# Mixture-of-experts stage with columns by rank, phases without clearing blocks, and a reordered passage between them

## The chip, the cores and the metric

One core of a Trainium2 chip runs the whole program in one launch. The metric is the device time of an execution in microseconds (us); lower is better.

## The reference

`x` has 8 sequences of 256 tokens of width 256 (2048 tokens), `ctx` the same shape. Four layers follow one another, each added to `x`:

```python
x = x + xattn0(layernorm(x), ctx, ctx)   # 16 heads of 16, no projections
x = x + moe(layernorm(x))                # below
x = x + xattn1(layernorm(x), ctx, ctx)   # causal, with Wq, Wk, Wv, Wo
x = x + sparse_ffn(layernorm(x))         # 16 blocks of 64 hidden units, top 4 of them per token

def moe(x):                              # 64 experts, top 8, hidden width 192
    scores = softmax(x @ gate_w.T)
    topk_w, topk_ids = top_k(scores, 8)
    topk_w = topk_w / topk_w.sum(-1)
    # for every expert e, over the tokens that chose it:
    #   h = silu(x_e @ w_gate[e].T) * (x_e @ w_up[e].T);  out_e = h @ w_down[e].T
    return (out * topk_w).sum(over the 8 experts of a token)
```

So 2048 x 8 = 16384 pairs of a token and an expert are worked on, 256 an expert on the average. How they fall on the experts is known only when the kernel runs.

## The kernel before

**Phases.** The program is a row of phases, each a block in which every engine has its own stream of instructions; a block ends when all engines are through. `prepare` (L151) normalizes and stacks queries and keys. `attention` (L360) runs first as `a0`, in steps of half a sequence, with the class `Route` (L693) as side work: it picks the top 8, writes each token's row (values, weights, places) into a list of its expert in the DRAM tensor `expert_rows` (`k.sorted`; GpSimd's indirect DMA, L935, the "scatter"), projects the keys of the second attention and writes them (`write_keys`), and at the end builds the tables (`make_tables`, L1048). `experts` (L1252) follows, then `attention` as `a1`, which collects the experts' results, and `finish`, with the sparse layer, under the prefix `ff`. After each of the first four phases a block of its own, `sweep` (L82), has SyncE (SP) clear the semaphores that the phase used.

**Lists and columns.** Experts are ordered by how many tokens they got: rank 0 is the fullest. The instructions are fixed when the kernel is built, so each rank has a fixed room: four tiles of 128 tokens for ranks 0 to 3, three for 4 to 31, two for 32 to 63, 164 tiles in all (`RANK_TILES`, L35). `make_tables` fills `orders`: which expert stands at a rank, and where its list begins. What doesn't fit is done by the loop `rest` (L1320) one tile at a time, which is entered where `tiles_left` is above zero and then runs all of its `REST` tiles (its row and weight loads: L1356).

**An expert.** SP loads its rows (L1232: 128 rows of 352 words a tile, 176 KB) into a ring of 3 and its weights (384, 96 and 64 KB) into a ring of 4. Weights, tokens and hidden values are cut into a rounded part and the rest (`high`, `low`), and every product is three matmuls. For expert `q`:

- TensorE: `turn` (transposes of the rows of `q + 1`, up to two tiles a piece, L1402), `gate_up` (three blocks GATE, MIXED, UP of 2 x 3 matmuls over the expert's columns, L1420 to L1422) and `down` of `q - 1` (six matmuls of 256 columns a tile, L1436 to L1438). The order in its stream is GATE of `q`, transposes of `q + 1`, MIXED, second piece of transposes, UP, `down` of `q - 1`.
- ScalarE: rounds the weights (L1483, L1509), the transposed rows (L1493), takes silu of the gate (L1504), rounds `hidden` (L1515) and scales the result of each tile by the token's weight (L1522).
- VectorE: the `low` parts (`gu_low` L1572, `x_low` L1583, `down_low` L1599, `hidden_low` L1604) and the product silu(g) * u (L1591, L1595).
- GpSimd (POOL): sends each result tile to `expert_outs` by an indirect DMA (L1374).

**The passage to the experts.** In `Route`, SP does all of this in one order: a zero write into `expert_rows` in each of the first eight attention steps (`sync`, L866 to L871: unused rows of the lists must be zeros; each writes 1.4 MB and waits for `blank_set` from POOL), behind the loads of that step's stacks of queries and keys (L343); then in `sync_last` (L873) the loads of the first three experts' weights, the key writes, the waits for keys, zeros and scatters, and last the rows of experts 0, 1 and 2. Then the block ends, `sweep` runs, and `experts` begins with its first transposes.

## Time and profile before

| | |
|---|---|
| time before, median of 3 | 1001.37 us (999.73 to 1003.76) |
| the profiled execution: its own time, its span | 1006.82 us, 1005.0 us |
| mean granted clock of TensorE | 0.929 |
| TensorE matmuls busy (`PE`) | 815.5 us, 81% of the span |
| TensorE weight loads busy (`PEld`) | 674.0 us, 67% |
| VectorE busy (`DVE`) | 714.5 us, 71% |
| ScalarE busy (`ACT`) | 592.6 us, 59% |
| GpSimd busy (`POOL`) | 385.1 us, 38% |
| moved by DMA | 195.86 MB, mean 195 GB/s |

The profile is one execution. Busy shares are means over stages with different limits: `prepare` and `a0` take the first 308 us, the experts the time up to about 661 us, `a1` and `finish` the rest. Matmuls are pipelined, so a busy TensorE is not one at its peak. The first column of an order of time is the microsecond from the span's start; an arrow `<-` names what ended an idle time before an instruction.

### The profile page before, as it was taken

Reading aid. Unit: us, or ns where it says so; the run is one execution under the profiler, and the core shown is the slowest. Engines: PE = TensorE matmul, PEld = TensorE weight load, DVE = VectorE, ACT = ScalarE, POOL = GpSimd, SP = SyncE. Lnnn points to the kernel's source line nnn. Section 1 sums busy time; section 2 is a strip of 40 time slices with the busy share of each in tenths; the row PEclk is TensorE's granted clock in tenths of the full one; section 3 lists DMA queues with packets and bytes.
Section 4 is the critical chain, followed back from the end, with each engine's and each line's share of the span. In section 5 each row is a group of like instructions: output and inputs, shape, how many; then the busy total and the mean of one; then the engine's idle time right before and its main releaser. Section 6 shows DMA issues by size and latency. Waiting matters only on the chain. (4 is left out here: it accounts for less than half of the span.)

```text
span 1005.0 us, 20550 instructions
## 1 busy us (share of the span) xinstructions
PE 815.5 (81%) x6421; PEld 674.0 (67%) x6421; DVE 714.5 (71%) x2021; ACT 592.6 (59%) x1279; POOL 385.1 (38%) x388
## 2 busy tenths in 40 slices
PE   1167788876926999999999999924789899899998
PEld 1134454544715899999998888822567677678887
DVE  5767878885734788888889999925876777736533
ACT  3535655564314788888888888832255565654343
POOL 4430267667740455554554444433333500021100
PEclk9999888899866999999999999975799999999999
DMA  7799786644696688888888888654887643200001
GB/s 236 200 279 272 243 266 211 210 144 156 209 299 181 197 258 258 255 257 261 251 255 263 263 269 260 204 207 164 253 228 204 188 111 104 93 1 22 2 21 43
DMA packets 112960, 195.86 MB, mean 195 GB/s; under 512 B 18368, under 2 KB 83264, under 8 KB 110544
## 3 DMA queue, kind: packets, MB, share of 16 engines
q1 hardware_dynamic: 96784, 149.93, 50.1%
q0 software_dynamic: 16064, 44.58, 12.1%
q8 instruction: 53, 0.87, 0.4%
q14 instruction: 59, 0.48, 0.2%
HBM read 121.30 MB, written 72.88 MB: 193 GB/s over the span
## 5 line engine op out<-in xcount | busy, mean ns | idle before, releaser
L1374 POOL DMA_INDIRECT expert_outs<-ex_result,ex_places x164 | 162.4, 990 | 193.0 <-ACT ex_result L1522 109.1
L641 ACT ACTIVATE a_probs<-a_ps 128x512 f32<-128x512 f32 (+1 forms) x256 | 133.1, 539 | 82.2 <-PE a_ps L501 42.4
L935 POOL DMA_INDIRECT expert_rows<-rt_rows,rt_idx x128 | 126.0, 984 | 103.8 <-DVE rt_rows L1035 66.3
L1420 PE MATMUL ex_ps<-ex_x_high,ex_gu_high 128*128 128x256 f32 (+2 forms) x384 | 131.2, 342 | 11.7 <-DVE ex_x_low L1583 10.2
L1422 PE MATMUL ex_ps<-ex_x_high,ex_gu_low 128*128 128x256 f32 (+2 forms) x384 | 121.1, 315 | 0.0
L1421 PE MATMUL ex_ps<-ex_x_low,ex_gu_high 128*128 128x256 f32 (+2 forms) x384 | 120.8, 315 | 0.0
L582 DVE TENSOR_REDUCE a_negmax<-a_ps 128x2 f32<-128x512 f32 x128 | 84.8, 685 | 28.1 <-PE a_ps L484 27.8
L579 DVE TENSOR_REDUCE a_blockmax<-a_ps 128x3 f32<-128x384 f32 x128 | 70.2, 553 | 45.5 <-PE a_ps L487 43.9
L1436 PE MATMUL ex_ps<-ex_down_high,ex_hidden_high 128*128 128x256 f32 x328 | 93.1, 284 | 2.3 <-ACT ex_result L1522 2.2
L1437 PE MATMUL ex_ps<-ex_down_low,ex_hidden_high 128*128 128x256 f32 x328 | 92.6, 282 | 0.0
L1438 PE MATMUL ex_ps<-ex_down_high,ex_hidden_low 128*128 128x256 f32 x328 | 92.5, 282 | 0.0
L1420 PEld LDWEIGHTS ex_ps<-ex_x_high,ex_gu_high 128*128 128x128 f32 x384 | 73.3, 191 | 18.0 <-issue 15.4
L484 PE MATMUL a_ps<-stacked_keys,rows 96*128 96x256 bf16 x256 | 58.3, 319 | 20.5 <-DVE a_negmax L582 7.9
L1402 PE MATMUL ex_ps<-ident,rows 128*128 128x128 f32 x328 | 52.5, 277 | 26.9 <-PEq L84 26.9
L1421 PEld LDWEIGHTS ex_ps<-ex_x_low,ex_gu_high 128*128 128x128 f32 x384 | 73.5, 191 | 0.6
L1422 PEld LDWEIGHTS ex_ps<-ex_x_high,ex_gu_low 128*128 128x128 f32 x384 | 73.0, 190 | 1.2
L1515 ACT CAST ex_hidden_high<-ex_hidden 128x512 fp32r<-128x512 f32 (+2 forms) x64 | 47.5, 742 | 41.2 <-DVE ex_hidden L1595 41.2
L524 PE MATMUL a_ps<-a_probs,a_v_aug 128*32 128x256 f32 (+1 forms) x1024 | 69.5, 394 | 0.0
L1522 ACT ACTIVATE ex_result<-ex_ps,ex_weight 128x256 f32<-128x256 f32 x164 | 67.1, 469 | 2.7 <-PE ex_ps L1438 1.5
L2375 DVE TENSOR_TENSOR ff_hidden_low<-ff_hidden_full,ff_hidden_high 128x512 fp32r<-128x512 f32 x32 | 23.2, 725 | 61.7 <-ACT ff_hidden_high L2338 61.6
L1583 DVE TENSOR_TENSOR ex_x_low<-ex_ps,ex_x_high 128x512 fp32r<-128x512 f32 x96 | 58.8, 613 | 10.6 <-ACT ex_x_high L1493 6.9
L1436 PEld LDWEIGHTS ex_ps<-ex_down_high,ex_hidden_high 128*128 128x128 f32 x328 | 62.5, 191 | 3.3 <-ACT ex_result L1522 1.6
(322 smaller groups left out, 2261.8 us busy)
## 6 DMA issues: line engine op xcount, KB each, us to landing
rows<-expert_rows SPq DMA_DIRECT2D x164, 176.0 KB
w_gu<-in_w_gu_dram SPq DMA_DIRECT2D x64, 384.0 KB
gathered<-expert_outs SPq DMA_DIRECT2D x16, 1024.0 KB, 5.8
expert_rows<-rt_blank SPq DMA_DIRECT2D x8, 1408.0 KB
stacked_keys<-k_stack SPq DMA_DIRECT2D x32, 192.0 KB, 4.3
w_down<-in_w_down_dram SPq DMA_DIRECT2D x64, 96.0 KB
stacked_keys<-k_stack SPq DMA_DIRECT2D x32, 128.0 KB, 4.1
w_down<-in_w_down_dram SPq DMA_DIRECT2D x64, 64.0 KB
```

Of the source, the lines that this page charges most:

```text
L524: last = pe.matmul(outs_dq[VW * r:VW * (r + 1), first:SEQ], v_aug[:, b_par, j, s, :], probs[:, 4 * g + r, j * SEQ:j * SEQ + SEQ - first], ...
L579: nc.vector.tensor_reduce(blockmax[:, u % 2, s, :], ps[:, QK_BANKS[s % 3], 0:cols].rearrange("p (b n) -> p b n", n=P), AX.X, ALU.max, nega ...
L582: nc.vector.tensor_reduce(negmax[:, u % 2, :, s], ps[:, QK_BANKS[s % 3], :].rearrange("p (j n) -> p j n", j=2), AX.X, ALU.max, negate=True ...
L641: nc.scalar.activation(probs[:, s, 0:cols], ps[:, 2 + s % 2, 0:cols], ACT.Exp, scale=scale).then_inc(exped, 1)
L935: nc.gpsimd.indirect_dma_start(k.sorted, bass.IndirectOffsetOnAxis(ap=self.idx[:, 2 * m + j, s:s + 1], axis=0), self.rows[:, m % ROUTE_RIN ...
L1374: nc.gpsimd.indirect_dma_start(k.outs, bass.IndirectOffsetOnAxis(ap=places[:, t:t + 1], axis=0), result[:, t % R], None).then_inc(placed[t ...
L1420: pe.matmul(bank, high, x_high[:, u, c, 0:tokens], start=(c == 0), stop=False)
L1421: pe.matmul(bank, high, x_low[:, u, c, 0:tokens], start=False, stop=False)
L1422: last = pe.matmul(bank, low, x_high[:, u, c, 0:tokens], start=False, stop=(c == DC - 1))
L1436: pe.matmul(bank, hidden_high[:, u, c, at], down_high[:, u, c, :], start=(c == 0), stop=False)
L1437: pe.matmul(bank, hidden_high[:, u, c, at], down_low[:, u, c, :], start=False, stop=False)
L1438: last = pe.matmul(bank, hidden_low[:, u, c, at], down_high[:, u, c, :], start=False, stop=(c == 1))
```

## The change

- `RANK_TILES` becomes `RANK_COLUMNS`: ranks 0 to 31 get columns in steps of 32 (512 three times, 448 twice, 416, 384 five times, 352 twice, 320 ten times, 288 nine times), ranks 32 to 63 stay at 256. Matmuls, roundings and products of gate and up work on that many columns, and the last tile of an expert has fewer rows in its load, its transposes, its result and its scatter. The down matmuls keep whole tiles. `make_tables` compares the counts with columns, and `REST` goes from 112 to 124.
- `sweep` goes. The semaphores of a phase stay allotted through the next one, in whose stream SP clears them (`clear_spent`, `retire`).
- SP waits for the scatters, loads the rows of expert 0, then waits for the key writes. The rows of experts 1 and 2 are loaded at the start of the `experts` block.
- The zero writes are issued by ScalarE, in the third part of each of the first eight attention steps, instead of by SP.

The diff, cut to its core (the same three lines about `used`, `held` and `retire` stand in each phase; the widths of L1489, L1496, L1512, L1586 and L1602 change as those shown):

```diff
-RANK_TILES = [4] * 4 + [3] * 28 + [2] * 32
+RANK_COLUMNS = [512] * 3 + [448] * 2 + [416] * 1 + [384] * 5 + [352] * 2 + [320] * 10 + [288] * 9 + [256] * 32
 SEQUENCE = list(range(EXPERTS))
-KIND_TILES = [RANK_TILES[r] for r in SEQUENCE]
-MOST = max(RANK_TILES)
+KIND_COLUMNS = [RANK_COLUMNS[r] for r in SEQUENCE]
+KIND_TILES = [-(-c // P) for c in KIND_COLUMNS]
+MOST = max(KIND_TILES)
 STATIC = sum(KIND_TILES)
-GROUPS_OF_KINDS = [(4, slice(0, 4)), (3, slice(4, 32)), (2, slice(32, EXPERTS))]
-WIDEST = 1
-SPANS = {t: [(a, min(WIDEST, t - a)) for a in range(0, t, WIDEST)] for t in sorted(set(RANK_TILES))}
-ZONE = P * WIDEST
+ZONE = P
+GROUPS_OF_KINDS = [(c, slice(KIND_COLUMNS.index(c), KIND_COLUMNS.index(c) + KIND_COLUMNS.count(c))) for c in sorted(set(KIND_COLUMNS))]
 AHEAD = 3
+
+
+def rows_of(q, j):
+
+    return min(P, KIND_COLUMNS[q] - P * j)
+
+
 BOUNDED = "the tables hold indices of experts and rows of lists by construction"
-REST = 112
+REST = 124
...
-def sweep(nc, used):
-
-    with nc.Block() as block:
-
-        @block.sync
-        def _(sp):
-            left = sorted(sem.num for sem in used)
-            while left:
-                n = 1
-                while n < len(left) and left[n] == left[0] + n:
-                    n += 1
-                sp.sem_clear(range(left[0], left[0] + n))
-                left = left[n:]
+def clear_spent(eng, k):
+
+    left = sorted(sem.num for sem in k.spent)
+    while left:
+        n = 1
+        while n < len(left) and left[n] == left[0] + n:
+            n += 1
+        eng.sem_clear(range(left[0], left[0] + n))
+        left = left[n:]
+
+
+def retire(k, held, used):
+
+    k.held.close()
+    k.held, k.spent = held, used
...
-        used = []
-        sem = phase_semaphores(nc, ctx, "prep", used)
+        used, held = [], ExitStack()
+        sem = phase_semaphores(nc, held, "prep", used)
...
-        sweep(nc, used)
+        retire(k, held, used)
...
                 side.sync_first(sp, lambda: load((0, 0)))
+                clear_spent(sp, k)
...
     def sync(self, sp, st):
-        n = 4 * st[0] + st[1]
-        if n < 8:
-            sp.wait_ge(self.blank_set, 1)
-            lists = self.k.sorted.rearrange("(e n) w -> n e w", e=EXPERTS)[0:P, 8 * n:8 * n + 8]
-            sp.dma_start(lists, self.blank[:].unsqueeze(1).to_broadcast([P, 8, ROW])).then_inc(self.blanked, 16)
+        pass
 
     def sync_last(self, sp):
         k = self.k
...
             load_down(sp, k, expert, q, k.down_in[q])
         for b in range(2, BATCH):
             self.write_keys(sp, b)
-        for j in range(KEYS):
-            sp.wait_ge(self.keys_out[j], 32 * BATCH // KEYS)
         for done, count in self.attention_done:
             sp.wait_ge(done, count)
         sp.wait_ge(self.blanked, 16 * 8)
         for r in range(ROUTE_RING):
             sp.wait_ge(self.scattered[r], 16 * 2 * TOP_K * len(range(r, BATCH, ROUTE_RING)))
-        for q in range(AHEAD):
-            _, *begins = load_order(self.nc, sp, k, q)
-            load_rows(sp, k, q, begins)
+        _, *begins = load_order(self.nc, sp, k, 0)
+        load_rows(sp, k, 0, begins)
+        for j in range(KEYS):
+            sp.wait_ge(self.keys_out[j], 32 * BATCH // KEYS)
...
-        for n, least in enumerate(EXPERTS - sum(t > m for t in RANK_TILES) for m in range(min(RANK_TILES), MOST)):
-            then(nc.vector.tensor_scalar(kept, rank, float(least), None, ALU.is_gt))
-            then(nc.vector.tensor_scalar(own_tiles, kept, float(min(RANK_TILES)), None, ALU.add) if n == 0 else
-                 nc.vector.tensor_tensor(own_tiles, own_tiles, kept, ALU.add))
-        nc.vector.tensor_scalar(self.diagonal[:, 0, E:2 * E], ident, own_tiles, None, ALU.mult).then_inc(self.kinds_ready, 1)
+        dve.wait_ge(self.lines_ready, 1)
+        then(nc.vector.scalar_tensor_tensor(picked, self.order[:], rank, self.columns[:], ALU.is_equal, ALU.mult))
+        then(nc.vector.tensor_reduce(own_columns, picked, AX.X, ALU.add))
+        nc.vector.tensor_scalar(self.diagonal[:, 0, E:2 * E], ident, own_columns, None, ALU.mult).then_inc(self.kinds_ready, 1)
...
-        then(nc.vector.tensor_scalar(kind_n, counts[:], float(P - 1), None, ALU.add))
+        then(nc.vector.tensor_tensor(extra, counts[:], self.ps[:, E:2 * E], ALU.subtract))
+        then(nc.vector.tensor_scalar(extra, extra, 0.0, None, ALU.max))
+        then(nc.vector.tensor_scalar(kind_n, extra, float(P - 1), None, ALU.add))
         then(nc.vector.tensor_scalar(kind_n, kind_n, 7, None, ALU.logical_shift_right))
-        then(nc.vector.tensor_tensor(left, kind_n, self.ps[:, E:2 * E], ALU.subtract))
-        then(nc.vector.tensor_scalar(left, left, 0.0, None, ALU.max))
+        then(nc.vector.tensor_copy(left, kind_n))
...
+        n = 4 * st[0] + st[1]
+        if s == 2 and n < 8:
+            act.wait_ge(self.blank_set, 1)
+            lists = self.k.sorted.rearrange("(e n) w -> n e w", e=EXPERTS)[0:P, 8 * n:8 * n + 8]
+            act.dma_start(lists, self.blank[:].unsqueeze(1).to_broadcast([P, 8, ROW])).then_inc(self.blanked, 16)
...
-    for begin, (at, width) in zip(begins, SPANS[KIND_TILES[q]]):
-        sp.dma_start(k.rows[:, q % ROWS_RING, at:at + width].rearrange("p t w -> p (t w)"),
-                     k.sorted[bass.ds(begin, P * width)].rearrange("(p t) w -> p (t w)", p=P)).then_inc(k.lists_in[q % ROWS_RING], 16)
+    for j, begin in enumerate(begins):
+        rows = rows_of(q, j)
+        sp.dma_start(k.rows[0:rows, q % ROWS_RING, j], k.sorted[bass.ds(begin, rows)]).then_inc(k.lists_in[q % ROWS_RING], 16)
...
+                for q in range(1, AHEAD):
+                    _, *begins = load_order(nc, sp, k, q)
+                    load_rows(sp, k, q, begins)
+                clear_spent(sp, k)
                 before = None
...
+                        n_rows = rows_of(q, t - FIRST[q])
                         pool.wait_ge(placed_at, q + 1)
                         pool.wait_ge(result_ready, t + 1)
-                        nc.gpsimd.indirect_dma_start(k.outs, bass.IndirectOffsetOnAxis(ap=places[:, t:t + 1], axis=0),
-                                                     result[:, t % R], None).then_inc(placed[t % R], 16)
+                        nc.gpsimd.indirect_dma_start(k.outs, bass.IndirectOffsetOnAxis(ap=places[0:n_rows, t:t + 1], axis=0),
+                                                     result[0:n_rows, t % R], None).then_inc(placed[t % R], 16)
...
-                            last = pe.transpose(bank[:, c, (j % 2) * P:(j % 2 + 1) * P], rows[:, q % RR, j, c * P:(c + 1) * P], k.ident[:])
+                            n_rows, at = rows_of(q, j), (j % 2) * P
+                            last = pe.transpose(bank[:, c, at:at + n_rows], rows[0:n_rows, q % RR, j, c * P:(c + 1) * P], k.ident[0:n_rows, 0:n_rows])
...
                 def gate_up(q, block):
-                    tokens = KIND_TILES[q] * P
+                    tokens = KIND_COLUMNS[q]
...
                 def cut_x(q, piece):
                     if q >= KINDS or piece >= PIECES[q]:
                         return
-                    n, width = PIECE[q] + piece, P * min(2, KIND_TILES[q] - 2 * piece)
+                    n, width = PIECE[q] + piece, min(2 * P, KIND_COLUMNS[q] - 2 * P * piece)
...
-                        nc.scalar.activation(result[:, t % R], ps[:, 3 + t % 3, 0:D], ACT.Identity, scale=weight[:, t:t + 1]).then_inc(result_ready, 1)
+                        n_rows = rows_of(q, t - FIRST[q])
+                        nc.scalar.activation(result[0:n_rows, t % R], ps[0:n_rows, 3 + t % 3, 0:D], ACT.Identity, scale=weight[0:n_rows, t:t + 1]).then_inc(result_ready, 1)
```

## Rows read from the trace of the kernel before

**Rows 1.** Busy time by stretch: us (instructions) of PE, PEld, DVE, ACT, POOL; clock; DMA share; GB/s

```profile
345.20:512.70 167.50, 167.50 (x1182) 165.62 (x1181) 139.99 (x308) 140.04 (x308) 86.40 (x86) 1.00 0.82 252
525.50:654.40 128.90, 119.26 (x955) 114.39 (x953) 117.13 (x281) 110.11 (x253) 54.05 (x57) 1.00 0.80 252
```

**Rows 2.** Order of time, TensorE, one three-tile expert: start, us, instruction, idle time before it

```profile
477.20 0.34 PE L1420 MATMUL ex_ps<-ex_x_high,ex_gu_high 128*128 128x384 f32 x1
...
483.16 0.34 PE L1420 MATMUL ex_ps<-ex_x_high,ex_gu_high 128*128 128x384 f32 x1
```

**Rows 3.** Order of time, TensorE, one two-tile expert

```profile
580.73 0.36 PE L1420 MATMUL ex_ps<-ex_x_high,ex_gu_high 128*128 128x256 f32 x1 [0.34 <-DVE ex_x_low L1583]
...
583.39 0.28 PE L1436 MATMUL ex_ps<-ex_down_high,ex_hidden_high 128*128 128x256 f32 x1
...
584.71 0.28 PE L1438 MATMUL ex_ps<-ex_down_high,ex_hidden_low 128*128 128x256 f32 x1
585.33 0.36 PE L1420 MATMUL ex_ps<-ex_x_high,ex_gu_high 128*128 128x256 f32 x1 [0.34 <-DVE ex_x_low L1583]
```

**Rows 4.** Order of time, ScalarE, the same expert

```profile
581.42 0.62 ACT L1515 CAST ex_hidden_high<-ex_hidden 128x512 fp32r<-128x512 f32 x1 [0.62 <-DVE ex_hidden L1595]
581.94 0.83 ACT L1522 ACTIVATE ex_result<-ex_ps,ex_weight 128x256 f32<-128x256 f32 x2
582.67 0.62 ACT L1483 CAST ex_gu_high<-w_gu 128x512 fp32r<-128x512 f32 x1
```

**Rows 5.** Order of time, VectorE, the same expert

```profile
583.32 0.69 DVE L1572 TENSOR_TENSOR ex_gu_low<-w_gu,ex_gu_high 128x512 fp32r<-128x512 f32 x1 [0.22 <-ACT ex_gu_high L1483]
...
585.11 0.42 DVE L1591 TENSOR_TENSOR ex_hidden<-ex_act_g,ex_ps 64x256 f32<-64x256 f32 x1
585.56 0.42 DVE L1595 TENSOR_TENSOR ex_hidden<-ex_act_g,ex_ps 128x256 f32<-128x256 f32 x1
```

**Rows 6.** Groups by form, 345 to 662 us: count, busy us, mean ns, idle before

```profile
L1422 PE MATMUL ex_ps<-ex_x_high,ex_gu_low 128*128 128x384 f32 x168 | 56.7, 338 | 0.0
...
L1422 PE MATMUL ex_ps<-ex_x_high,ex_gu_low 128*128 128x256 f32 x192 | 54.2, 283 | 0.0
...
L1515 ACT CAST ex_hidden_high<-ex_hidden 128x768 fp32r<-128x768 f32 x28 | 23.5, 838 | 17.4 <-DVE ex_hidden L1595 17.4
...
L1515 ACT CAST ex_hidden_high<-ex_hidden 128x512 fp32r<-128x512 f32 x32 | 19.8, 620 | 19.6 <-DVE ex_hidden L1595 19.6
L1591 DVE TENSOR_TENSOR ex_hidden<-ex_act_g,ex_ps 64x384 f32<-64x384 f32 x28 | 15.6, 558 | 3.0 <-ACT ex_act_g L1504 0.3
...
L1591 DVE TENSOR_TENSOR ex_hidden<-ex_act_g,ex_ps 64x256 f32<-64x256 f32 x32 | 13.6, 424 | 1.7 <-ACT ex_act_g L1504 0.7
...
L1583 DVE TENSOR_TENSOR ex_x_low<-ex_ps,ex_x_high 128x256 fp32r<-128x256 f32 x27 | 11.5, 425 | 0.9
```

**Rows 7.** Order of time, TensorE, first instruction of the experts' stage

```profile
308.28 1.08 PE L1402 MATMUL ex_ps<-ident,rows 128*128 128x128 f32 x4 [26.86 <-PEq L84]
```

**Rows 8.** DMA queues, 294 to 295 us: packets, MB, share of 16 engines

```profile
q0 software_dynamic: 44, 0.10, 30.1%
```

**Rows 9.** Order of time, SP's queue, ahead of the experts' stage

```profile
299.04 1.94 SPq L1232 DMA_DIRECT2D rows<-expert_rows  x4
...
305.40 1.88 SPq L1232 DMA_DIRECT2D rows<-expert_rows  x4
```

**Rows 10.** Waits of TensorE, 50 to 105 us: total us, times, longest

```profile
PE a_ps L484 <- DMA stacked_keys<-k_stack: 6.3, 3, 4.6
```

**Rows 11.** Order of time, SP's queue, start of the first attention

```profile
57.26 0.43 SPq L871 DMA_DIRECT2D expert_rows<-rt_blank  x1
...
61.54 1.81 SPq L343 DMA_DIRECT2D stacked_keys<-k_stack  x3
```

**Rows 12.** Order of time, SP's queue, around the first phase boundary

```profile
52.37 0.36 SPq L206 DMA_DIRECT2D q_stack<-w_gu  x1
53.46 0.37 SPq L446 DMA_DIRECT2D a_v_raw<-in_ctx_dram  x1
```

More of the change, by code:

```diff
@@ L686, in _ @@
                 side.scalar_last(act)
-        sweep(nc, used)
+        retire(k, held, used)
 KEYS = 4
@@ L715, in open @@
         self.below = sb("below", [P, E, MOST], F32)
+        self.columns = sb("columns", [P, E], F32)
         self.lines = sb("lines", [P, E, MOST], F32)
@@ L909, in gpsimd @@
         nc.gpsimd.memset(k.w_down[0:P - HALF, :, 1, :], 0.0).then_inc(self.blank_half, 1)
-        nc.gpsimd.memset(self.below[:], 0.0).then_inc(self.lined, 1)
-        nc.gpsimd.memset(self.line_no[:], 0).then_inc(self.lined, 1)
-        pool.wait_ge(self.lined, 2)
-        spans = [(kinds, at, width) for tiles, kinds in GROUPS_OF_KINDS for at, width in SPANS[tiles]]
-        for kinds, at, width in spans:
-            count = len(range(*kinds.indices(E)))
-            nc.gpsimd.memset(self.below[:, kinds, at:at + width], float(P * (at + width) - ZONE)).then_inc(self.lined, 1)
-            nc.gpsimd.iota(self.line_no[:, kinds, at:at + width], [[0, count], [-1, width]], base=ZONE,
-                           channel_multiplier=-width).then_inc(self.lined, 1)
-        pool.wait_ge(self.lined, 2 + 2 * len(spans))
+        nc.gpsimd.iota(self.line_no[:], [[0, E], [0, MOST]], base=ZONE, channel_multiplier=-1).then_inc(self.lined, 1)
+        for j in range(MOST):
+            nc.gpsimd.memset(self.below[:, :, j], float(P * (j + 1) - ZONE)).then_inc(self.lined, 1)
+        pool.wait_ge(self.lined, 1 + MOST)
+        for columns, kinds in GROUPS_OF_KINDS:
+            nc.gpsimd.memset(self.columns[:, kinds], float(columns)).then_inc(self.lined, 1)
+            nc.gpsimd.memset(self.below[:, kinds, (columns - 1) // P], float(columns - ZONE)).then_inc(self.lined, 1)
+        pool.wait_ge(self.lined, 1 + MOST + 2 * len(GROUPS_OF_KINDS))
         nc.gpsimd.tensor_copy(self.lines[:], self.line_no[:]).then_inc(self.lines_ready, 1)
@@ L1057, in then @@
             dve.wait_ge(own, steps[0])
-        key, picked, tiles, left, ends, begins = (work[:, n, :] for n in range(6))
-        own_key, rank, own_tiles, rest_expert, rest_tile, rest_count, spare, kept = (cell[:, n:n + 1] for n in range(8))
+        key, picked, extra, left, ends, begins = (work[:, n, :] for n in range(6))
+        own_key, rank, own_columns, rest_expert, rest_tile, rest_count, spare, kept = (cell[:, n:n + 1] for n in range(8))
         ident = k.ident[:, 0:E]
@@ L1118, in make_tables @@
         then(nc.vector.tensor_scalar(rest_expert, rest_expert, float(E - 1), None, ALU.min))
-        then(nc.vector.tensor_tensor(key, counts[:], picked, ALU.mult))
+        then(nc.vector.tensor_tensor(key, extra, picked, ALU.mult))
         then(nc.vector.tensor_reduce(rest_count, key, AX.X, ALU.add))
@@ L1285, in experts @@
         row_places = rows[:, :, :, D + EXPERTS:ROW].bitcast(I16)
-        ROWS_IN = [16 * sum(len(SPANS[t]) for t in KIND_TILES[q % RR:q + 1:RR]) for q in range(KINDS)]
+        ROWS_IN = [16 * sum(KIND_TILES[q % RR:q + 1:RR]) for q in range(KINDS)]
         cleared = sem("cleared")
@@ L1635, in _ @@
                 rest(dve, step)
-        sweep(nc, used)
+        retire(k, held, used)
 ADDS = 3
@@ L2499, in build @@
                 "p (u k a n) -> p u k a n", u=2, k=2, a=3)
-            k.stack0_in = [first.enter_context(nc.semaphore(f"a0_stack_in{j}")) for j in range(4)]
-            k.stacks_written = [first.enter_context(nc.semaphore(f"stacks_written{u}")) for u in range(2)]
+            k.stack0_in = [ctx.enter_context(nc.semaphore(f"a0_stack_in{j}")) for j in range(4)]
+            k.stacks_written = [ctx.enter_context(nc.semaphore(f"stacks_written{u}")) for u in range(2)]
             prepare(nc, k)
```

46 lines of the change are left out of this document (22 added, 24 removed).

## The prediction

> **What bounds the kernel now.** I read four kinds of view. First the busy time by stretch, to see who limits the expert stage [rows 1]. While three-tile experts are worked on, TensorE is busy for all of the 167.5 us, VectorE and ScalarE for 140. While two-tile experts are, it is busy 119.3 of 128.9 us: something else limits there. The order of time gives the pace: a three-tile expert takes 483.16 - 477.20 = 5.96 us [rows 2], a two-tile one 585.33 - 580.73 = 4.60 us, and in the latter TensorE stands idle before its first matmul until VectorE's `x_low` is there [rows 3]. The orders of ScalarE and VectorE show the loop that makes 4.60 [rows 4, 5]. From the rounding of `hidden` (L1515) at 581.42, ScalarE takes 0.52 to its first `result` and 0.73 for two of them; 0.65 goes from the start of `gu_high` to that of VectorE's cut of it at 583.32, 1.79 (that cut and `x_low`) to the first gating product, 0.45 to the second, 0.46 to the next rounding: 4.60 in sum. So that stage is a loop over ScalarE and VectorE, and TensorE's own work for two tiles is shorter.
>
> Then the passage into the expert stage. TensorE stands still for 26.86 us, to 308.28 [rows 7]. The queue of the scatters still moves data between 294 and 295 [rows 8]. SP issues the rows of expert 0 from 299.04, those of expert 2 end at 305.40 + 1.88 = 307.28, and only then does the block end [rows 9]. Last, the start of the first attention: in its first 50 us TensorE waits 6.3 us for stacked keys [rows 10], whose loads SP issues behind a zero write of 1.4 MB [rows 11].
>
> **Part by part: columns.** The counts per expert that the reference's routing gives for these inputs, sorted, begin 446, 431, 394, 373, 366, 357, 349; none lies above its new limit (the tightest changed one is 303 under 320). The static columns fall from 20992 to 19456, by 1536, but the tiles rise from 164 to 166: ranks 4 and 5 get 448 and 416 columns, four tiles instead of three. Gate and up are 18 matmuls an expert, and one of 384 columns takes 338 ns against 283 at 256 [rows 6]: 0.43 ns a column. TensorE saves 18 x 1536 x 0.43 ns = 11.9 us. Each extra tile brings six down matmuls (the twelve from 583.39 to 584.71 run 0.12 apart [rows 3]) and two transposes of at most that: 0.96, for two tiles 1.9. Net 10.0. Shorter transposes of the cut tiles I bound by 0 and 0.2 us an expert, and take 0, for the next reason.
>
> The loop over ScalarE and VectorE has to get shorter as well. At 384 columns it is 4.60, plus a third `result` of 0.36, plus 0.22 (L1515, 838 against 620 ns), plus twice 0.13 (L1591, and the same for the other product), plus a second `x_low` of at most 0.43 [rows 6]: 5.87, just under TensorE's 5.96. At 288 columns the widths count a quarter: 4.60 + 0.36 + 0.06 + 0.07, and 0.2 for an `x_low` of 64 elements: 5.3. TensorE needs 5.96 - 96 x 18 x 0.43 ns = 5.22. At 320 the loop gives 5.4 and TensorE 5.47. So the nine experts of 288 columns are held up by about 0.1 each, or use up a head start that the first two-tile experts have now: 0.9 us off. Expert stage: -9.1. Bounds: -4 (rival 1) and -12 (the cut transposes count, the loop hides). POOL's scatters, the row loads and the weight roundings stay as many but for two tiles, and all lie beside TensorE.
>
> **First rows sooner.** SP's order becomes: scatters landed, rows of expert 0, key writes landed, block end; rows of 1 and 2 open the next block. The scatters have landed soon after 295 [rows 8]. Twelve issues from 299.04 to 307.28 in three runs of 1.9 leave 1.3 between two runs [rows 9], for reading the table; with 1.0 ahead of the first run it ends at 295.1 + 1.0 + 1.9 = 298.0. Key writes, ahead in the same queue, have landed some 1.0 before 299.04, so they end the wait at about 298, and no block end is later than that. 704 KB of rows at the 252 GB/s of the stage [rows 1] take 2.8 us: TensorE starts at 300.8 instead of 308.28: **-7.5**; bounds -6 (the landing of the rows takes as much again) and -8.5. One dropped clearing block is in this. The rows of expert 1 are then issued by 302.2, those of 2 by 305.4, each behind a register read; an expert of four tiles takes over 6 us, so the first are wanted within it and the second after it. The transfer of expert 0 no longer shares with them. The clearing instructions now stand in SP's stream behind these loads; what is queued behind them, the loads of expert 3, waits for TensorE anyway.
>
> **Clearing blocks.** From SP's last issue of the first phase (52.37 + 0.36) to its first of the next (53.46) pass 0.73 us [rows 12], which hold two block ends and the clearing. One end stays. I take 0.4 for each of the three blocks not yet counted: **-1.2** (bounds 0 and -2.2).
>
> **Zero writes from ScalarE's queue.** SP issues the first at 57.26 and the stacks behind it until 61.54 + 1.81 = 63.35 [rows 11]. The zeros ahead of them are 1.4 MB, 5.7 us at 252 GB/s; without them the stacks are bound by their own issue, 0.43 sooner than now. One wait of 4.6 us and two shorter ones make up the 6.3 [rows 10]; I take half, **-3.0**. Bounds: -6.3, the whole wait; on the other side +5.7, since ScalarE, with nothing to wait for in its steps 0 and 1, sends two zero writes at once, and the stacks could be served after both. The issues cost ScalarE eight times 0.43 us, beside an engine that waits for TensorE's scores; without that cover 3.4 us. Its own wait for `blank_set` is met by POOL's first instruction of the phase, so nothing is held behind it.
>
> Here the Trainium skill speaks against the change (DMA: Bandwidth & Descriptors, "Issuing engines are not separate DMA queues"): DMAs from whatever engine run on the same 16 DMA engines and interleave, so a second issuer saves only the time of the issue. By that rule the part would be worth some 0.4 us at the first stack, and the sum would be 2.6 us less gain. No row of before can show such sharing.
>
> **Tables.** VectorE's steps in `make_tables` change by a handful in number, beside the scatters: nothing.
>
> **Sum.** -9.1 - 7.5 - 1.2 - 3.0 = -20.8 on the profiled execution, which took 1006.8 us (span 1005.0): 986.0. The median of the runs is 1001.4, 5.4 below it; on that scale **980.6 us**.
>
> **Rivals.** (1) The loop over ScalarE and VectorE takes over in the cut experts: its shares per expert and per tile (`result`, `gu_high`, `gu_low`) don't shrink, and the small second `x_low` may wait for transposes that come after the middle block. For it: 5.87 and 5.96 lie only 0.09 apart. Against it: 4.60 adds up without a hidden term. The stage gives -4, the total is 985.7. (2) The zero writes gain nothing, because the same bytes go over the same engines at the same time, or cost up to 5.7: 984 to 989. For it: 1.4 MB more is in flight in steps 0 and 1; against it: the stacks no longer stand in line behind zeros. The skill's rule above is this rival's. (3) More falls away than counted: cut transposes, nearly all stack waits: 973. (4) Slower than before: one expert's count above its new columns. Then the `rest` loop runs, and always for all 124 tiles. Each loads 752 KB (rows 176, weights 576), 3.0 us at 252 GB/s: +370, 1350 us. It decides at one token over a limit; the nearest changed limit is 17 away, so it takes other inputs than these. (5) Rows sooner bring little, if something other than SP's issues ends the block: TensorE starts at 305, the total is 985. Against it: of the nine microseconds from 299.04 to 308.28, six are row issues.
>
> **How the numbers follow.** The forecast as summed 0.60; rival 1 0.12; rival 2 0.09; rival 3 0.11; rival 5 0.03; rival 4 0.02; no effect of any part 0.03. The likeliest case gives 980.6. The range 971 to 989 takes in rivals 1, 2, 3 and 5, all of one sign, and leaves out their mixtures and rival 4. Faster by over 0.5% (below 996.4; 0.5% is about what a measurement of this kernel can tell from no change) 0.95; within 0.5% 0.02; slower 0.03.
>
> **What would show each step.** Between the first matmuls of two experts 5.2 to 5.3 us at 288 columns, 5.45 to 5.5 at 320, and 4.60 as before at 256; 5.6 or more at 288 is rival 1. The idle time of TensorE ahead of expert 0 about 19 us instead of 26.86; over 23 is rival 5. The waits for stacked keys in the first attention at most 3.5 us in sum; 6 or more is rival 2. Between two phases 0.3 to 0.5 us less. A miss by more than the range would need a new wait: of expert 1 for its rows, or of TensorE for `result` in the six four-tile experts.

## The result and the profile after

The changed kernel takes 997.72 us (median of 15 runs, 990.22 to 1001.05), the kernel before 1000.9 us (15 runs, 997.83 to 1010.0): a ratio of 0.9943, 95% interval 0.9918 to 0.9968. Forecast were 980.6 us and 971 to 989. The direction was right, the size was not: about 6 us of the 20.8 came. The ratios leave out the few executions that ran more than 1.5% above the fastest of their kernel; the medians do not.

Where they came, by stage, in two profiles of either kernel:

| us | before | before, again | after | after, again | forecast |
|---|---|---|---|---|---|
| own time of the profiled execution | 1006.82 | 1000.23 | 999.97 | 992.41 | |
| first attention, start of step 0 to start of step 15 | 154.4 | 152.9 | 158.5 | 155.5 | -3.0 |
| passage: start of step 15 to the first transpose of expert 0 | 100.4 | 99.6 | 94.8 | 93.5 | -7.5 |
| first gate matmul of expert 0 to that of expert 63 | 342.6 | 342.6 | 336.6 | 336.9 | -9.1 |
| from there to the last matmul | 347.7 | 343.5 | 348.2 | 345.0 | -0.8 |

The stretch ahead of step 0 and the 3.5 us between expert 0's first transpose and its first gate matmul are in no row. The passage gave most of what was forecast, the experts two thirds, and the first attention got longer.

**Experts.** The busy time by stretch of the changed kernel, for about five experts of 320 columns and six of 288 (columns as in [rows 1]):

```profile
411.70:439.90 28.20, 28.20 (x211) 26.86 (x210) 22.92 (x56) 23.62 (x56) 14.39 (x15) 1.00 0.82 247
467.90:499.90 32.00, 32.00 (x251) 30.75 (x250) 26.38 (x67) 27.27 (x66) 16.78 (x18) 1.00 0.81 238
```

TensorE is busy for all of both: it is the bound there, as at 384 columns [rows 1]. Its order of time, one expert of 320 columns, from its first matmul to the next expert's:

```profile
417.38 0.31 PE L1431 MATMUL ex_ps<-ex_x_high,ex_gu_high 128*128 128x320 f32 x1
...
419.28 0.31 PE L1432 MATMUL ex_ps<-ex_x_low,ex_gu_high 128*128 128x320 f32 x1
419.42 0.31 PE L1433 MATMUL ex_ps<-ex_x_high,ex_gu_low 128*128 128x320 f32 x1
419.66 0.33 PE L1413 MATMUL ex_ps<-ident,rows 64*128 64x64 f32 x2
419.93 0.41 PE L1431 MATMUL ex_ps<-ex_x_high,ex_gu_high 128*128 128x320 f32 x1
...
423.06 0.31 PE L1431 MATMUL ex_ps<-ex_x_high,ex_gu_high 128*128 128x320 f32 x1
```

The pace is 423.06 - 417.38 = 5.68 us, not the 5.47 of the forecast. Matmuls start every 0.14 to 0.15 us, as 320 columns would have it. But 0.24 pass from the start of the last matmul ahead of the two small transposes (419.42) to them, and 0.27 from their start to the next matmul. The same place in the kernel before, and one with 96-row transposes in the changed kernel:

```profile
449.76 0.34 PE L1422 MATMUL ex_ps<-ex_x_high,ex_gu_low 128*128 128x384 f32 x1
449.94 0.38 PE L1402 MATMUL ex_ps<-ident,rows 128*128 128x128 f32 x2
450.07 0.42 PE L1420 MATMUL ex_ps<-ex_x_high,ex_gu_high 128*128 128x384 f32 x1
```

```profile
390.90 0.32 PE L1433 MATMUL ex_ps<-ex_x_high,ex_gu_low 128*128 128x352 f32 x1
391.06 0.33 PE L1413 MATMUL ex_ps<-ident,rows 96*128 96x96 f32 x2
391.17 0.41 PE L1431 MATMUL ex_ps<-ex_x_high,ex_gu_high 128*128 128x352 f32 x1
```

There it is 0.18 and 0.13, here 0.16 and 0.11. With 32-row transposes, at 288 columns of the changed kernel, it is 0.23 and 0.23:

```profile
486.01 0.29 PE L1433 MATMUL ex_ps<-ex_x_high,ex_gu_low 128*128 128x288 f32 x1
486.24 0.30 PE L1413 MATMUL ex_ps<-ident,rows 32*128 32x32 f32 x2
486.47 0.40 PE L1431 MATMUL ex_ps<-ex_x_high,ex_gu_high 128*128 128x288 f32 x1
```

So a pair of 64- or 32-row transposes seems to cost some 0.2 us above what whole ones would, though the busy time counts none of it as idle; experiment 4 puts it at 0.24 (64 rows) and 0.22 (32 rows) an expert.

**Passage.** TensorE's first instruction of the experts' stage, and SP's queue ahead of it:

```profile
306.84 0.90 PE L1413 MATMUL ex_ps<-ident,rows 128*128 128x128 f32 x3 [21.29 <-DMA rows<-expert_rows]
```

```profile
302.12 1.94 SPq L1238 DMA_DIRECT2D rows<-expert_rows  x4
```

The idle time fell from 26.86 [rows 7] to 21.29 (forecast: about 19), and its releaser is now the rows' transfer. From the end of their issues (304.06) to their use pass 2.8 us, what the forecast took for them.

**First attention.** TensorE's wait for the row maxima between 50 and 216 us in the kernel before (that for stacks is [rows 10]), its two waits for transfers in the changed one, then the zero writes (ScalarE's queue), the stack loads (SP's queue) and the DMA queues between 57 and 64 us of the changed one:

```profile
PE a_ps L501 <- DMA rows<-a_maxrows: 0.8, 2, 0.5
```

```profile
PE a_ps L493 <- DMA stacked_keys<-k_stack: 7.3, 1, 7.3
PE a_ps L510 <- DMA rows<-a_maxrows: 5.5, 4, 2.3
```

```profile
57.12 1.06 ACTq L1195 DMA_DIRECT2D expert_rows<-rt_blank  x2
```

```profile
57.45 3.78 SPq L351 DMA_DIRECT2D rows<-q_stack  x3
61.28 4.26 SPq L351 DMA_DIRECT2D stacked_keys<-k_stack  x3
```

```profile
q10 hardware_dynamic: 955, 1.34, 52.6%
q1 hardware_dynamic: 547, 0.76, 40.9%
```

Two zero writes go out at once, take half of the 16 engines, and the last three stack issues need 4.26 us instead of 1.81 [rows 11]. The wait for stacks grew by 1.0 us, that for the row maxima by 4.7: together 12.8 us instead of 7.1. Not all of this is added time, as other waits get shorter beside a longer one: from step 0 to step 15 TensorE stood idle for 37.2 us instead of 33.2.

**Clearing blocks.** From SP's last issue of the first phase to its first of the next now pass 53.52 - (52.77 + 0.36) = 0.39 us instead of 0.73 [rows 12]:

```profile
52.77 0.36 SPq L214 DMA_DIRECT2D q_stack<-w_gu  x1
53.52 0.37 SPq L454 DMA_DIRECT2D a_v_raw<-in_ctx_dram  x1
```

### The profile page after: what moved, and what is told of

Read it like the earlier page. It is cut to its first block and busy times, and to the rows that moved or that the text cites. A ratio compares the mean times of both kernels' runs of the same rounds, so it can differ in the third digit from the quotient of the medians.

```text
span 998.1 us, 20550 instructions
## 1 busy us (share of the span) xinstructions
PE 808.6 (81%) x6437; PEld 665.0 (67%) x6437; DVE 706.4 (71%) x2019; ACT 587.7 (59%) x1281; POOL 382.8 (38%) x391
## 5 line engine op out<-in xcount | busy, mean ns | idle before, releaser
L1384 POOL DMA_INDIRECT expert_outs<-ex_result,ex_places x166 | 160.0, 964 | 191.5 <-ACT ex_result L1534 89.6
L1431 PE MATMUL ex_ps<-ex_x_high,ex_gu_high 128*128 128x256 f32 (+7 forms) x384 | 127.5, 332 | 11.6 <-DVE ex_x_low L1595 10.1
L1433 PE MATMUL ex_ps<-ex_x_high,ex_gu_low 128*128 128x256 f32 (+7 forms) x384 | 116.6, 304 | 0.0
L1432 PE MATMUL ex_ps<-ex_x_low,ex_gu_high 128*128 128x256 f32 (+7 forms) x384 | 116.5, 303 | 0.0
L1534 ACT ACTIVATE ex_result<-ex_ps,ex_weight 128x256 f32<-128x256 f32 (+1 forms) x166 | 69.9, 468 | 5.3 <-PE ex_ps L1449 2.4
L1526 ACT CAST ex_hidden_high<-ex_hidden 128x512 fp32r<-128x512 f32 (+6 forms) x64 | 44.8, 700 | 42.8 <-DVE ex_hidden L1607 42.8
L1413 PE MATMUL ex_ps<-ident,rows 128*128 128x128 f32 (+1 forms) x332 | 51.9, 273 | 21.3 <-DMA rows<-expert_rows 21.3
L533 PE MATMUL a_ps<-a_probs,a_v_aug 128*32 128x256 f32 (+1 forms) x1024 | 67.3, 384 | 0.0
L493 PE MATMUL a_ps<-stacked_keys,a_qst 96*128 96x128 bf16 (+1 forms) x256 | 52.7, 259 | 14.8 <-DMA stacked_keys<-k_stack 7.6
```

The lines of the kernel that those rows point to most:

```text
L493: last = pe.matmul(bank[:, at:at + keys], qst[0:ROWS, u, s, j * P:(j + 1) * P], kst[0:ROWS, u, s, 0:keys], start=True, stop=True)
L1384: nc.gpsimd.indirect_dma_start(k.outs, bass.IndirectOffsetOnAxis(ap=places[0:n_rows, t:t + 1], axis=0), result[0:n_rows, t % R], None).the ...
L1431: pe.matmul(bank, high, x_high[:, u, c, 0:tokens], start=(c == 0), stop=False)
L1432: pe.matmul(bank, high, x_low[:, u, c, 0:tokens], start=False, stop=False)
L1433: last = pe.matmul(bank, low, x_high[:, u, c, 0:tokens], start=False, stop=(c == DC - 1))
```

## Experiments

Each median is over 6 to 12 runs beside the kernel before. Single runs of one kernel lie up to 18 us apart, so stages are compared in the profiles and totals by their ratios.

**1. The same two kernels again.**

> The changed kernel once more, unedited, so that a second profile shows what repeats. If the stage times are the kernel's own, each of these comes back within 0.5 us: 5.96, 5.69 and 5.39 us from expert to expert at 384, 320 and 288 columns, 16.9 us from the third-last row before to the third step of the first attention (53.6 to 70.5), the first gate matmul of expert 0 at 310, the passage from the last attention step into the last phase 2.2 us longer than in the kernel before. If the two microseconds of that last passage, and the late steps of the first attention (142 to 212 us, 2 us longer than before), are chance of one execution (a clock granted lower), they change here by a microsecond or more while the expert stage does not. Time against the kernel before: 0.99 to 1.00.

> The kernel before, unedited, for a second profile of it. The stage from the first gate matmul of expert 0 to that of expert 63 should come back at 342.6 within 0.3 us, the passage from the last attention step to expert 0's first transpose at 100.35 within 1.5. The first attention (154.4 us), the second (150.2), the way from there to the last phase (30.2) and the last phase (118.5) took 152.9 to 158.5, 144.4 to 149.2, 28.2 to 32.5 and 117.0 to 118.6 in kernels that do the same work there. If those are chance of an execution, they come back here within the same bounds, and no cause has to be sought for the 2 us by which the changed kernel's first profile is longer between the second attention and the last phase.

The changed kernel: 994.9 us, ratio 0.9935 (0.9909 to 0.9961). The paces came back to 0.02 us. The first attention was 3.0 us shorter and the passage 1.3, so expert 0's first gate matmul came at 305.7 instead of 310.3: those figures were not the kernel's own within 0.5. Of the 3.0 us, 1.7 are TensorE's busy time (119.6 instead of 121.3, at a mean granted clock of 0.91 instead of 0.90), 1.3 its idle time. The kernel before: 1003.43 us, ratio 1.0 (0.9965 to 1.0035), with the stages of the table. The stretch behind the experts took 340.2 to 348.3 us in the 14 profiles of kernels that do the same work there; what the change does to it can't be read from them. The experts' stage repeats far better once expert 0 is left out, whose own time varies from 7.1 to 8.1 us whatever is changed: from the first gate matmul of expert 1 to that of expert 63 pass 334.6 and 334.5 us in the kernel before and 329.0 to 329.1 in the eight profiles with the columns and the transposes of the change.

**2. Zero writes back in SP's queue.**

```diff
     def sync(self, sp, st):
-        pass
+        n = 4 * st[0] + st[1]
+        if 0 <= n < 8:
+            sp.wait_ge(self.blank_set, 1)
...
+            sp.dma_start(lists, self.blank[:].unsqueeze(1).to_broadcast([P, 8, ROW])).then_inc(self.blanked, 16)
...
-        n = 4 * st[0] + st[1]
-        if s == 2 and n < 8:
-            act.wait_ge(self.blank_set, 1)
...
-            act.dma_start(lists, self.blank[:].unsqueeze(1).to_broadcast([P, 8, ROW])).then_inc(self.blanked, 16)
```

> The changed kernel with the eight zero writes back in SP's queue, one a step behind the loads of the stacks, as in the kernel before. Theory: two zero writes at once from ScalarE's queue (2.8 MB from 57.1 us) share the DMA engines with the stacks of steps 2 to 4 and delay them; then steps 2, 3 and 4 start at 68.0, 76.4 and 85.5 us as before instead of 70.5, 80.0 and 90.0, the end of the first attention and the first gate matmul of expert 0 come about 4 us sooner (306 instead of 310.3), and the total falls by 3 to 4 us. Rival: the delay comes from elsewhere (semaphores cleared in SP's stream, a lower clock); then steps 2 to 4 stay at 70 to 90 and the total does not move. The waits on stacked keys would be 6.3 us in either reading of the kernel before.

992.71 us, ratio 0.9898 (0.9859 to 0.9936). Steps 2, 3, 4 start at 67.7, 76.5 and 85.1 us, as expected, and the first attention takes 152.9. SP still clears the semaphores in its stream here, so the rival with that cause falls. Over seven profiles with the zeros of the change the first attention takes 155.0 to 160.5, mean 157.0; over three with the zeros in SP's order 152.9 to 154.4, mean 153.4. The move costs 3.6 us. TensorE's idle time in it tells the same: 35.7 to 38.6 us in the seven, mean 37.3, against 32.3 to 33.2, mean 32.8. In the total 2.2 us of the expected 3 to 4 are seen, within what the totals can tell.

**3. When, and from which queue.** Three kernels place the zero writes otherwise: from SP at steps 8 to 15 (`zeros_late`: `n = 4 * st[0] + st[1] - 8`, `if 0 <= n < 8`), from ScalarE at the same steps (`zeros_act_late`), and from ScalarE at steps 1 to 8 (`zeros_act_one`).

> The changed kernel with the eight zero writes in SP's queue, in steps 8 to 15 instead of 0 to 7 (133 to 212 us), where the DMA engines are 0.62 busy. The lists' first 128 rows, which they clear, are not the rows the scatters write. If stacks wait because of zeros on the same engines, the waits on stacked keys (7.3 us) shrink below 3 us, step 4 starts at 82 to 84 us instead of 90.0 (85.5 in the kernel before), and the total falls by 5 to 8 us against the changed kernel. If the stacks are bound by their own loads, whatever else moves, step 4 stays at 85 and the total falls by 4 at most, or less where zeros now delay scatters and key loads.

> The changed kernel with the zero writes issued by ScalarE, as in the change, but in steps 8 to 15 instead of 0 to 7. It parts the queue from the time. In SP's queue at steps 8 to 15 the first attention's steps 0 to 15 took 146.2 us, in the changed kernel 155.5 to 158.5, with the zeros in SP's queue at steps 0 to 7 152.9. If the time of the zeros is what costs, this one takes 146 too, and the total is that of the kernel with late zeros in SP's queue, 985 us. If ScalarE's queue costs by itself (its issue time in front of the exponentials, or a second queue that takes turns with SP's), it stands at 149 or more and the total 3 us higher.

> The changed kernel with ScalarE's zero writes one step later, in steps 1 to 8, so that one goes out ahead of the scores of step 2 instead of two at once (ScalarE has nothing to wait for in its first two steps). If the pair is what costs more than SP's order did, step 2 starts at 67 to 68 us here instead of 70.3, step 4 at 85, and the first attention is as long as with the zeros in SP's queue at steps 0 to 7 (152.9). If any zero write beside the stacks costs the same, step 2 comes at 67 but the later steps fall behind as in the changed kernel, to 155.5 or more at step 15.

| zero writes | median us | ratio (95%) | first attention | wait for stacks | for row maxima |
|---|---|---|---|---|---|
| SP, steps 0 to 7 | 992.71 | 0.9898 (0.9859 to 0.9936) | 152.9 | 7.7 | 0.9 |
| ScalarE, 0 to 7 (the change, again) | 994.9 | 0.9935 (0.9909 to 0.9961) | 155.5 | 7.5 | 5.2 |
| ScalarE, 1 to 8 | 992.68 | 0.9921 (0.9887 to 0.9954) | 154.2 | 4.3 | 7.7 |
| ScalarE, 8 to 15 | 987.0 | 0.9873 (0.9832 to 0.9914) | 151.6 | 0.8 | 10.8 |
| SP, 8 to 15 | 985.07 | 0.9823 (0.9792 to 0.9854) | 146.2 | 0.7 | 0.6 |

For `zeros_late` the time counts, and by more than the 5 to 8 us expected: the median is 9.8 us lower than the changed kernel's, and step 4 starts at 78.9. In steps 0 to 7 the DMA engines were 0.90 busy with the zeros there (`zeros_sp`), in steps 8 to 15 (up to the start of the last) 0.67; with the zeros moved it is 0.50 and 0.95. The first half gets shorter by 7.1 us (69.1 instead of 76.2) and the second longer by 0.5. The expectation for `zeros_act_late` named two outcomes, 146 and 149 or more; it is 151.6, so the queue counts too. Of the 5.4 us above `zeros_late` 2.7 are idle time of TensorE; the other 2.7 are longer busy time, at a mean granted clock of 0.89 instead of 0.91, and whether the queue brings that about is not shown. In `zeros_act_one` step 2 starts at 67.0 and step 4 at 86.9, and the first attention takes 154.2: the pair of zero writes was part of the cost, not all. The waits of SP's late zeros and of ScalarE's late zeros, in this order:

```profile
PE a_ps L493 <- DMA stacked_keys<-k_stack: 0.7, 1, 0.7
PE a_ps L510 <- DMA rows<-a_maxrows: 0.6, 1, 0.6
```

```profile
PE a_ps L510 <- DMA rows<-a_maxrows: 10.8, 6, 2.9
PE a_ps L493 <- DMA stacked_keys<-k_stack: 0.8, 1, 0.8
```

The order of ScalarE, SP's queue and TensorE in steps 13 and 14 of the latter shows where the wait for the maxima comes from:

```profile
186.24 0.38 ACTq L1195 DMA_DIRECT2D expert_rows<-rt_blank  x1
...
188.36 0.34 ACT L674 COPY a_maxrows<-a_ps 16x256 bf16<-16x256 bf16 x1
```

```profile
188.73 2.17 SPq L466 DMA_DIRECT2D rows<-a_maxrows  x2
```

```profile
194.97 0.39 PE L510 MATMUL a_ps<-rows,stacked_keys 98*128 98x256 bf16 x2 [1.88 <-DMA rows<-a_maxrows]
```

ScalarE sends the zeros in the third part of a step and copies the row maxima in the fourth. Two transfers of 4 KB, which TensorE needs next, then run beside 1.4 MB. SP's order (`zeros_late`, step 14) had it the other way: maxima first (195.95), zeros behind them (197.40):

```profile
195.95 1.40 SPq L466 DMA_DIRECT2D rows<-a_maxrows  x2
197.40 0.44 SPq L881 DMA_DIRECT2D expert_rows<-rt_blank  x1
```

**4. Transposes.** `full_turn` turns all 128 rows of a cut tile, `turn_96` at least 96 (`n_rows = max(96, n_rows)`; the surplus columns are read by nothing). The edit of `full_turn`:

```diff
-                            last = pe.transpose(bank[:, c, at:at + n_rows], rows[0:n_rows, q % RR, j, c * P:(c + 1) * P], k.ident[0:n_rows, 0:n_rows])
+                            last = pe.transpose(bank[:, c, at:at + P], rows[:, q % RR, j, c * P:(c + 1) * P], k.ident[:])
```

> The changed kernel with transposes of all 128 rows for the last tile of each expert too; the columns beyond the expert's own are not read by anything, and all else stays cut. In the changed kernel TensorE is never idle in the experts of 320 columns, and yet one takes 5.69 us, not 5.43; before and after the two 64-row transposes stand gaps of 0.09 and 0.14 us that full ones do not have, while 96-row transposes have none. Theory: switching the array's form from 128 to 64 or 32 rows and back costs about 0.25 us an expert. Then the pace becomes 5.43 at 320 columns and about 5.2 at 288 (if the loop over ScalarE and VectorE, 5.3 by my sum, doesn't take over), and the total falls by 5 us. Rival 1 of the prediction: the loop over ScalarE and VectorE sets the pace; then the pace stays at 5.69 and 5.39 and the total does not move.

> The changed kernel with the transposes of every cut last tile done on 96 rows instead of 64 or 32 (the columns beyond the expert's own are not read). In the changed kernel's trace the 96-row transposes stand without a gap and the 64- and 32-row ones with two. If it is the array's form (64*128 and 32*128 against 128*128, under which a 96-row one runs too) that costs, the pace is that of full transposes, 5.45 us at 320 columns and 5.18 at 288. If any cut transpose is slower than a full one, in proportion to what is cut, the pace lies between that and the changed kernel's 5.69 and 5.39.

`full_turn`: 990.29 us, ratio 0.989 (0.9863 to 0.9918); `turn_96`: 988.93 us, ratio 0.9901 (0.9868 to 0.9933). The pace is 5.45 and 5.17 us with full transposes, 5.43 and 5.16 with 96 rows, against 5.69 and 5.39 in the changed kernel. The stage from expert 0 to 63 takes 331.5 us in both, 5.1 to 5.4 less; from expert 1 on it takes 324.4 and 324.0, which is 4.7 and 5.1 less. The medians are 4.6 and 6.0 us below the changed kernel's 994.9. One place of `full_turn` and one of `turn_96`:

```profile
418.97 0.31 PE L1433 MATMUL ex_ps<-ex_x_high,ex_gu_low 128*128 128x320 f32 x1
419.11 0.60 PE L1413 MATMUL ex_ps<-ident,rows 128*128 128x128 f32 x4
419.47 0.39 PE L1431 MATMUL ex_ps<-ex_x_high,ex_gu_high 128*128 128x320 f32 x1
...
420.28 0.31 PE L1433 MATMUL ex_ps<-ex_x_high,ex_gu_low 128*128 128x320 f32 x1
420.43 0.38 PE L1413 MATMUL ex_ps<-ident,rows 128*128 128x128 f32 x2
420.56 0.39 PE L1431 MATMUL ex_ps<-ex_x_high,ex_gu_high 128*128 128x320 f32 x1
```

```profile
402.07 0.31 PE L1434 MATMUL ex_ps<-ex_x_high,ex_gu_low 128*128 128x320 f32 x1
402.21 0.33 PE L1414 MATMUL ex_ps<-ident,rows 96*128 96x96 f32 x2
402.32 0.39 PE L1432 MATMUL ex_ps<-ex_x_high,ex_gu_high 128*128 128x320 f32 x1
```

A 96-row transpose is as cut as one of 64 rows and has no gap (the trace writes its form 96*128, not 128*128 as the expectation had it). So it is not the cut that costs but the array's form at 64 and 32 rows. The loop over ScalarE and VectorE, the rival named ahead of the run, does not hold the pace at 5.69 and 5.39.

**5. The other parts, undone one at a time.** `columns_128` takes the columns of the kernel before, `rows_before` loads the rows of experts 0 to 2 behind the key writes ahead of the block's end, `sweep_back` has the clearing blocks again:

```diff
-RANK_COLUMNS = [512] * 3 + [448] * 2 + [416] * 1 + [384] * 5 + [352] * 2 + [320] * 10 + [288] * 9 + [256] * 32
+RANK_COLUMNS = [512] * 4 + [384] * 28 + [256] * 32
...
-REST = 124
+REST = 112
```

```diff
-        _, *begins = load_order(self.nc, sp, k, 0)
-        load_rows(sp, k, 0, begins)
         for j in range(KEYS):
             sp.wait_ge(self.keys_out[j], 32 * BATCH // KEYS)
+        for q in range(AHEAD):
+            _, *begins = load_order(self.nc, sp, k, q)
+            load_rows(sp, k, q, begins)
...
-                for q in range(1, AHEAD):
-                    _, *begins = load_order(nc, sp, k, q)
-                    load_rows(sp, k, q, begins)
```

> The changed kernel with the columns of the kernel before (512 four times, 384 twenty-eight times, 256), so 164 tiles; all else of the change stays. It isolates the columns. The stage from the first gate matmul of expert 0 to that of expert 63 took 336.6 to 336.9 us in three kernels with the new columns, 342.6 in the kernel before. If the columns alone make that difference, it is 342.6 here (5.96 us at every 384-column expert), and the total is 6 us above the changed kernel, near no gain at all against the kernel before. Rival: part of the 6 us comes from the earlier start or from the semaphores cleared in SP's stream; then the stage takes 338 to 341 us here.

> The changed kernel with the rows of experts 0, 1 and 2 all loaded ahead of the block's end, behind the key writes, as in the kernel before. From the first matmul of the last attention step to the first transpose of expert 0 the kernel before took 100.35 us, four kernels with the change 93.5 to 94.8. Theory: this is the passage, the rows' issues (2 x 3.1 us) and the clearing block, and here it is about 100 us again, the total 6 us above the changed kernel. Rival: the scatters or key writes, which land late in both, set it and the rows only fill the wait; then it stays within 2 us of 94.

> The changed kernel with the clearing blocks of the kernel before: after each of the first three phases a block in which SP clears the phase's semaphores, and no clearing in the next phase's stream. It isolates the clearing blocks. By the prediction's term, 0.4 us for each block, the total is 1.2 to 1.6 us above the changed kernel (994.9), and each of the passages between phases 0.3 to 0.5 us longer; the times of one kernel lie 4 us or more apart, so the gaps in the trace decide, not the total. Rival: holding the semaphores into the next phase costs something there (clearing in front of SP's loads); then the passages come back shorter or equal, and the total is the same or lower.

`columns_128`: 996.78 us, ratio 0.9949 (0.9917 to 0.9981); the experts' stage takes 342.2 us, and from expert 1 on 334.5, the same as in the kernel before. So the columns make 5.4 of the 5.8 us; the other 0.4 lie in expert 0, where they vary from profile to profile. The total is only 2 us above the changed kernel's 994.9, within what the totals can tell; the expected 6 are seen in the stage alone. `rows_before`: 999.4 us, ratio 0.9985 (0.9956 to 1.0014); the passage takes 102.5 us against 93.4 to 96.5 with the new order, so its rival (within 2 us of 94) falls. `sweep_back`: 997.32 us, ratio 0.9952 (0.9926 to 0.9977); at the first boundary 0.74 us again instead of 0.39. The total is 2.4 us above 994.9 where 1.2 to 1.6 were expected, and the two ratios' intervals overlap.

**6. What the runs point to.** `combined` is the change with SP's zero writes at steps 8 to 15, full transposes, and

```diff
-RANK_COLUMNS = [512] * 3 + [448] * 2 + [416] * 1 + [384] * 5 + [352] * 2 + [320] * 10 + [288] * 9 + [256] * 32
+RANK_COLUMNS = [512] * 3 + [448] * 1 + [384] * 7 + [352] * 2 + [320] * 10 + [288] * 9 + [256] * 32
...
-REST = 124
+REST = 126
```

> What the runs point to, in one kernel: the change, with the zero writes in SP's queue at steps 8 to 15, full transposes of the last tiles, and ranks 4 and 5 at 384 columns (rank 3 at 448), so 164 tiles instead of 166. From the parts: 985.1 for late zeros, less 5.2 for full transposes, less 1.9 for twice 0.96 us of a fourth tile and 0.7 for 96 fewer columns: 977 us, 0.976 of the kernel before. If the loop over ScalarE and VectorE takes over once TensorE is relieved, the experts of 288 columns stay at 5.39 and the total at 980.

973.32 us, ratio 0.9723 (0.9687 to 0.9759): faster than both kernels, and than the 977 expected. Experts of 288 columns go at 5.17 us, so the loop over ScalarE and VectorE does not take over. The first attention takes 146.4 us, the passage 93.5, the experts' stage 329.2.

## Why the prediction was wrong

**Columns, forecast -9.1, measured -5.8: the term of the cut transposes.** The working bounded them by a gain of 0 and 0.2 us an expert and took 0. No bound was set on the side of a loss, although no row showed a transpose of fewer than 128 rows. They cost 0.2 to 0.25 us in each of the 22 experts whose last tile has 64 or 32 rows; undoing them gave back 4.7 to 5.1 us. By the Trainium skill (TensorEngine Tiling (Array Packing), "Key Properties"), a change of the tiling mode, as opposed to a change of the tile alone, drains the TensorEngine. The gaps on both sides of the 64- and 32-row transposes and their absence at 96 and 128 agree with it. The rule spoke against this change and was not weighed.

The rest of the columns' working held: from expert 1 on the stage falls by 10.1 us with full transposes and by 10.5 with 96 rows, where TensorE's net was put at 10.0. The 0.9 us taken off because the loop over ScalarE and VectorE would hold at 5.3 us was not there: with full transposes 288 columns go at 5.17. Rival 1 fell with that; its sign in the traces ("5.6 or more at 288") did not appear either, as the changed kernel goes at 5.39. The fourth tiles cost what was reckoned: the experts of ranks 3 to 6 together take 2.3 us more than before with full transposes, against 2.2 by the working's prices.

**Zero writes, forecast -3.0, measured +3.6: rival 2, with a step missing.** The forecast saw only the stacks, which would no longer stand in line behind zeros. In the runs they wait no less than before (7.3 us, where 6 or more was named as rival 2's sign). The rule of the Trainium skill quoted in the prediction (DMA: Bandwidth & Descriptors, "Issuing engines are not separate DMA queues") says just that of them, and the shares of q10 and q1 agree. The missing step is the row maxima: moving an instruction to another queue also moves it past what that queue stands before. ScalarE's part of the step lies ahead of the maxima's copy, SP's lay behind their transfer. The waits for the maxima went from 0.8 to 5.5 us. Two zero writes at once, the price the forecast did name, explain step 2 (70.5 instead of 68.0 us); sent one at a time, step 2 comes at 67.0, the wait for stacks falls to 4.3 and that for the maxima is 7.7. And the working never asked whether the zeros belong in these steps at all: moving them to steps 8 to 15 in SP's own order gave 6.7 us.

**Rows sooner, forecast -7.5, measured about -6.** Eleven profiles with the new order have the passage at 93.4 to 96.5 us, two of the kernel before at 100.4 and 99.6. It is the lower bound that was set. From the issue of expert 0's rows to TensorE's first transpose pass 4.7 us, as worked out. What was mis-sized stands ahead of the issue: by the working it comes 88.2 us after step 15 begins (296.1), and it came at 90.1 and 88.8 (91.1 and 90.4 in the kernel before). In the first of these profiles SP's wait for the scatters ended at 300.9 us, 88.8 after step 15 began, where the working has 87.2, and in the second at 86.7; why it varies was not tried. From there to the issue pass 1.2 and 2.1 us, not 1.0. Most of that is SP's read of the table that says where the expert's rows begin (L1229 in the changed kernel): it takes 0.53 us where the key writes have landed before it (both profiles of the kernel before, and `rows_before`), and 0.68 to 1.75 us in the eleven profiles with the new order, where they are still under way. Put back, the old order cost 8.5 us rather than 6: the key writes landed over 6 us behind the scatters in that execution, whose mean granted clock in the passage was 0.77, against 0.82 to 0.84 in the kernel before and the changed one.

**Clearing blocks, forecast 0.4 each.** Measured 0.34 at the first boundary, not measured at the others, and too small for the totals.

**Sum.** -5.8 - 6.0 + 3.6, and three times 0.34 for the other clearing blocks (an estimate from the one that was measured), make -9.2 where -20.8 were forecast; the ratios say -5.7 and -6.5 us. The 3 us between lie inside the 8 us by which the stretch behind the experts varies, and stay open. All terms but one had the sign that was forecast, and each of the three large ones lies within its own bounds or at one. The range failed because it took in the rivals one at a time: rival 2 alone gave 989 at most, and the shortfalls of the columns (3.3) and the passage (1.5) came on top of it. The unfavourable bounds together, -4 - 6 - 0 + 5.7 = -4.3, would have given 997.1 us.

## What to carry to other kernels

Before an operand is cut below a tile of 128 rows, look at what the array's form does to its neighbours: here 96 rows cost nothing extra, 64 and 32 cost 0.2 to 0.25 us each time, and busy time didn't show it. When a large transfer moves to another engine's queue, look for the smallest transfer on the critical path that it now precedes, and place it where the DMA engines have room rather than where the issuer has: here from a stretch at 0.90 to one at 0.67. A cost that no row shows needs a bound on the side of a loss too. And when several terms are uncertain for reasons of their own, the range has to hold their mixtures.

## What the runs showed of the hardware

- Two transposes in form 64*128 or 32*128 between matmuls in 128*128 take 0.24 us (64 rows) or 0.22 us (32 rows) more than two in 128*128, part of it ahead of them and part behind; two in 96*128 take no more than two in 128*128.
- Transfers of 4 KB issued behind one of 1.4 MB from another queue kept TensorE waiting up to 2.9 us a time; issued ahead of it, 0.6 at most.
- SP's read of a few table entries took 0.53 us with no key write in flight and 0.68 to 1.75 us beside transfers that were still running.
- A kernel with nothing changed in the second attention and the last phase varied there by 8 us from profile to profile (340.2 to 348.3).
